# Moving the first head pair's key, value and query projections from the stage ahead of the attention loop into its side work

**Profile.** One profiled execution on the slowest core, in us unless ns is written; L12 is line 12 of the kernel. 1 busy time (PEld: TensorE's weight loads), 2 busy tenths in 40 slices (PEclk: granted clock), 3 DMA queues, 4 the chain that ended last, 5 costly groups with the idle time before them and its releaser, 6 DMA issues.

```text
span 1711.0 us, 30863 instructions; the slowest of 8 cores (1681.3 to 1711.0 us)
## 1 busy us (share of the span) xinstructions
PE 1398.4 (82%) x9715; PEld 570.3 (33%) x9715; DVE 1014.8 (59%) x1965; ACT 1230.6 (72%) x1348; POOL 138.5 (8%) x162
## 2 busy tenths in 40 slices
PE   0798787876686778887788797989999999778996
PEld 0344323322133333433233342433334333333332
DVE  2667468645773368766786548446565575822345
ACT  1576575867575878897678886778688877898881
POOL 2011100021011100000000200001010101100000
PEclk9987777788798999999899899999999999999999
DMA  9433430227379731222313533347143601004555
GB/s 200 136 99 100 52 59 20 55 87 141 77 151 163 140 65 41 63 53 44 93 32 75 114 60 53 37 54 78 29 61 31 78 5 53 27 29 157 173 191 209
DMA packets 193546, 144.78 MB, mean 85 GB/s; under 512 B 139885, under 2 KB 165485, under 8 KB 191954
## 3 DMA queue, kind: packets, MB, share of 16 engines
q0 software_dynamic: 76640, 51.02, 20.2%
q1 hardware_dynamic: 101152, 82.72, 17.1%
q10 hardware_dynamic: 15600, 9.08, 2.0%
HBM read 136.76 MB, written 46.79 MB: 107 GB/s over the span
## 4 chain that ended last, share of the span: by engine, by line
PE 45%; DVE 22%; issue 11%; ACT 10%; DMA 6%; SPq 2%; another core or an unknown queue 1%; DVEq 1%; ACTq 1%
PE PS L768 9%; ACT pt L1527 8%; PE PB L790 7%; PE PA L790 7%; PE PG L667 3%; PE PS L713 3%; DVE r_q L816 3%; PE PG L652 3%; PE PG L461 2%; PE PG L433 2%; PE PG L412 2%; DMA mt_scr<-FA 2%; DVE r_s L818 2%; SPq L1581 2%; DMA a_scr<-bx 1%
## 5 line engine op out<-in xcount | busy, mean ns | idle before, releaser
L1527 ACT ACTIVATE pt<-PS 128x1024 bf16<-128x1024 f32 x1024 | 1019.9, 1026 | 314.4 <-PE PS L768 281.0
L790 PE MATMUL PA<-pt,vt 64*128 64x512 bf16 x2048 | 560.9, 396 | 36.0 <-DVE osb L867 33.9
L790 PE MATMUL PB<-pt,vt 64*128 64x512 bf16 x2048 | 561.6, 397 | 5.4 <-remote 5.3
L768 PE MATMUL PS<-qt,kt 64*128 64x512 bf16 x2048 | 420.5, 399 | 88.6 <-ACT pt L1527 84.4
L790 PEld LDWEIGHTS PA<-pt,vt 64*128 64x128 bf16 x2048 | 195.0, 98 | 139.1 <-issue 66.6
L768 PEld LDWEIGHTS PS<-qt,kt 64*128 64x128 bf16 x2048 | 111.9, 95 | 349.9 <-issue 297.1
L790 PEld LDWEIGHTS PB<-pt,vt 64*128 64x128 bf16 x2048 | 193.5, 98 | 94.6 <-issue 23.8
L816 DVE CAST r_q<-PG 128x512 bf16<-128x512 f32 x112 | 76.8, 686 | 114.5 <-PE PG L412 74.7
L412 PE MATMUL PG<-ckv,wk 128*128 128x512 bf16 x256 | 81.9, 429 | 27.8 <-DVE r_q L816 26.6
L433 PE MATMUL PG<-wv,ckv 128*128 128x128 bf16 x1024 | 78.6, 229 | 8.5 <-DVE vt L843 7.6
L433 PEld LDWEIGHTS PG<-wv,ckv 128*128 128x128 bf16 x1024 | 64.6, 103 | 42.7 <-issue 41.1
(11 more groups left out here) (242 smaller groups left out, 1651.4 us busy)
## 6 DMA issues: line engine op xcount, KB each, us to landing
FA<-x SPq DMA_DIRECT2D x32, 512.0 KB, 3.5
bx<-x SPq DMA_DIRECT2D x32, 256.0 KB
sg_scr<-osb SPq DMA_DIRECT2D x32, 256.0 KB, 2.1
a_scr<-bx SPq DMA_DIRECT2D x32, 256.0 KB, 2.5
mt_scr<-FA SPq DMA_DIRECT2D x32, 256.0 KB, 7.6
FA<-fw POOLq DMA_DIRECT2D x32, 256.0 KB, 4.6
FA<-fw POOLq DMA_DIRECT2D x8, 1024.0 KB, 8.4
FA<-sg_scr SPq DMA_DIRECT2D x16, 512.0 KB, 4.0
```

The costliest lines, as they stand in the source:

```text
L768: m = e.matmul(sb_[:, h * 512:(h + 1) * 512], kt[64 * h:64 * h + 64, p % 2, kc * 128:(kc + 1) * 128], qt[64 * h:64 * h + 64, p % 2, qb * 5 ...
L790: m = e.matmul(PB if h else PA, vt[r, p % 2, k, 64 * h:64 * h + 128], pt[r, k % RING, h * 512:(h + 1) * 512], start=(k + cross == 0), stop ...
L1527: e.activation(pt[:, i % RING, :], s_bank(i), AF.Exp, scale=0.125).then_inc(sem["a_ex"], 1)
```

**Timings so far.**

- time, median of 3 runs: 1706.23 us (1704.09 to 1717.02)
- profiled execution, its own time: 1712.56 us
- span of its slowest core (core 3): 1711.0 us (others 1681.3 to 1701.7)
- TensorE busy: 1398.4 us (82%)
- ScalarE busy: 1230.6 us (72%)
- VectorE busy: 1014.8 us (59%)
- loop's exponentials (L1527): 1024 of 1026 ns, 1019.9 us
- granted TensorE clock of core 3: 0.920 mean; 0.71 to 0.81 from 80 to 260 us

**Computes.**

```python
def _L0_attn_ref(x, ...):                      # 16 heads of 64, latent width 512
    h = layernorm(x) * ln_scale + ln_bias
    c_q = h @ w_down_q.T                       # 1024 -> 512
    c_kv = h @ w_down_kv.T
    q = heads(c_q @ w_up_q.T); k = heads(c_kv @ w_up_k.T); v = heads(c_kv @ w_up_v.T)
    q, k = rope(q), rope(k)
    attn = softmax(q @ k.T / 8)                # 4096 keys
    return (attn @ v) @ w_out.T + x

xn = layernorm(x)
s = _L0_attn_ref(xn, ...)
g = silu(_L0_ffn_ref(xn, ...))                 # top 511 tokens: attention and a 4096-wide MLP
return x + s * g
```

**Modification.** Before, the walk over the tiles makes keys and values of blocks 0 to 5 and queries of blocks 0 to 3 of the first pair, and `head()` makes keys and values of blocks 6 and 7 in the loop's first 8 side steps. After, the walk makes keys and values of blocks 0 and 1 and queries of block 0; `head()` makes keys and values of blocks 2 to 7 and then queries of blocks 1 to 3, in 30 side steps. Eleven turns move (4 of keys, 4 of values, 3 of queries), and all side work behind them comes 22 steps later.

```diff
--- before.py
+++ after.py
@@ -27,7 +27,7 @@
 NKC = S // 128
 NU = NP * NQB
 NS = NU * NKC
-HEAD = NBLK - 2
+HEAD = 2
 RING = 8
 QUADS = NKC // 4
 BIG = float(2 * S)
@@ -676,6 +676,8 @@
             for b2 in range(HEAD, NBLK):
                 yield from k_turn(0, b2)
                 yield from v_turn(0, b2)
+            for qb in range(1, NQB):
+                yield from q_turn(0, qb)
 
 
         nc_ = 0
@@ -721,7 +723,7 @@
                 if j == 0:
                     for _ in k_turn(0, b2):
                         pass
-                elif j == 1 and b2 < NQB:
+                elif j == 1 and b2 == 0:
                     for _ in q_turn(0, b2):
                         pass
                 elif j == 2:
@@ -1365,7 +1369,7 @@
                 yield True
 
         def head():
-            for _ in range(2 * (NBLK - HEAD)):
+            for _ in range(2 * (NBLK - HEAD) + NQB - 1):
                 yield False
                 yield True
```

**After the run.** Change in run time: +2.2%.

The changed kernel takes 1745.98 us (median of 4 runs, 1739.56 to 1746.52) against 1705.16 us of the kernel before on the same chip: ratio 1.0216, 95% interval 1.0183 to 1.025. It is slower by 2.2%; whether by more than 2% the interval leaves open.

What follows compares the result with a forecast made beforehand. Ahead of the loop it took TensorE and the keys' round trip to set the pace, then ScalarE for 12 tiles and TensorE for three. The terms, -21 + 8 = -13 us from 1706, gave 1694 us, range 1681 to 1708.

Steps and rivals of the forecast that it cites:

- the term for the loop: In the loop: 22 side steps added at the front, taken up near the end, 22 x 0.37 = 8 us given back.
- the keys' round trip: Ahead of the loop: without moved key turns ScalarE bounds 12 tiles, about 3.45 us each; 21 us less with the query turn.
- no new wait: In the loop: keys come six steps ahead of their use, so no new wait is expected.
- The way to the other side: Loop longer bound by TensorE at lowered clock, feed-forward delay reaching output stage: 29 us against 12 us gained, 1723 us.

Runs made afterwards that it cites:

- Both edits together: The changed kernel with mask steps 10 apart and the base output's work of units 4 to 7 done in later units: 1714.1 and 1718.8 us.

**Why the prediction was wrong.**

The prediction was a gain: 21 us ahead of the loop, 8 us given back in it, 1694 us. Measured was a loss of 41 us, 1746 us.

**The step that failed** is the term for the loop. It put the delay of all later side work by 22 steps at 22 x 0.37 = 8 us and new waits at nothing. The runs showed 52 us more in steps 128 to 256 and 17 us more in steps 832 to 896, and a kernel that was only delayed, with nothing moved, lost 50 us.

**Main cause.** The change delays all side work by 22 steps, and among it a chain of transfers whose length is set by time, not by steps: the mask's eight rounds of gather, transpose and four stores. This train takes 115 us before and 124 us after the change from its second to its last transpose, but 66 attention steps pass in it before and only 49 after. The 17 missing steps have to be made elsewhere at 1.47 us each (375.3 us for the next 256 steps), 25 us, and the train is 9 us longer: by this estimate 34 of the 52 us that steps 128 to 256 lost. The shift is the cause and the moved projections are not: with 22 empty side steps added to the kernel before and nothing moved, the kernel took 1757.5 us and these steps 264.5 us (216.5 before, 268.5 after the change). With all projections moved and only the shift mostly undone, it took 1717.8 us, and the steps 228.3 us, 12 us more than before the change.

**Why the steps are missing.** The projections of the next pair act as a spacer between the mask's rounds. They come in a portion of 40 steps at each pair's first step, 128, and the shift carried more of the feed-forward part's empty waiting steps behind that mark. These used the portion up by step 181 instead of 197, and then the rounds stood 6 steps apart, 9 us at 1.47 us, where these rounds took 15 to 19 us and a round takes 18 to 21 us on average (105 to 124 us for six, in all runs). Placing them 10 steps apart brought 61 steps into the train and took 21.5 us off the stretch; that is 3.9 us of a shorter train and 12 x 1.47 = 18 us of steps.

**The base output takes part.** Its loads and stores are issued from the same queue as the mask's stores, and VectorE's copies of the output banks wait for them. Without that work in the stage the train took 105.4 us instead of 123.7, and the stretch 34.8 us less; that is 18.3 us of a shorter train and 11 x 1.47 = 16 us of steps, the same working as above. Both edits together gave 40.8 us, not the sum of 56.3, so they remove mostly the same standing time (here the working gives 49, too much by 8). In the changed kernel steps 216 to 224 alone take 31 us, 7.5 us with the base output away; but the train's last round ends in them, so most of this is already counted in the train.

**The other 18 us** stand around the train, and the traces show where. From step 128 to the train's start 14 steps took 38.7 us before and 42 steps 86.2 us after, so the 28 steps that are new there cost 1.70 us each and not 1.47. From its end to step 256, 48 steps took 60.7 us before and 37 take 52.5 us after, so the 11 steps fewer gave back 8.2 us and not 16. The kernel that was only delayed has 86.8 and 53.2 us there, so this too comes with the shift; no run splits it by cause.

**Each term of the prediction.**
- That the tiles ahead of the loop lose the keys' round trip and become bound by ScalarE, worth 21 us: right in its mechanism. The first exponential starts 23.0 us earlier (median of the cores), and ScalarE is busy for 36.9 of 38.0 us there. A late tile takes 3.17 us; 3.45 had been forecast, and it was 4.8 to 5.0 before. That the number fits is in part luck: it was worked out from core 3, which before the change stood at the lowered clock of 0.81 (16 matmuls in 4.20 us, 3.45 us on core 4), and on core 3 the gain was 38 us.
- That the added side work costs 22 x 0.37 = 8 us: steps 0 to 128 take 9.4 us more, and a step with this work 1.26 us where 1.33 had been forecast. That 9.4 is near 8 is in part luck, because 22 empty steps with nothing moved cost these steps 3.5 us already. The term failed as the sum of all that the loop would give back. It prices a step by what work it holds, 1.33 us with side work and 0.96 without, and takes for granted that a delayed piece of work costs the same wherever it lands. A stage that waits for transfers has no price by the step.
- That no new wait was to be expected, because keys are made six steps ahead of use: right for the keys, and too narrow. The new waits belong to work that the diff does not touch: the mask's transfers and the base output's, and VectorE's last work.
- The way to the other side that was named, TensorE's lowered clock for longer and the feed-forward part reaching the output stage, 1723 us: not what happened. Its last side step moved from 843 to 863 (counted from the program) and the output stage begins at 940, before and after. What the delay met was a boundary of units at step 867, where VectorE's last 30 us of work held up the copies of the output banks: +17.4 us in steps 832 to 896. With the shift undone these steps took 71.9 us, as before (71.0). Starting only that last work 14 steps later took 9 us off.
- The clock was lower in the lossy stretch (0.74 of full speed after, 0.93 before, 500 to 600 us on core 3), but TensorE also stood idle for more of it. With the shift mostly undone and the projections still moved it was 0.86 there. Nothing here shows the clock as a cause of its own, and no run separated it.

In sum, by the medians of the cores: -23.0 us ahead of the loop, then +9.4 (steps 0 to 128), +52.0 (to 256), -4.7 (to 832), +17.4 (to 896) and -7.7 (to the end), +43.1 us; the time of the slowest core, without a profile, moved by 41 us. The -7.7 us are no gain of the change: they come from a granted clock of 0.81 on cores 0 and 1 in the profiled execution of the kernel before. On cores 4 to 7, which had no such stretch, the loss is 52.0 us.

**What to carry to other kernels.**

Where side work is placed by a count of steps, a shift moves everything behind it, and the question is what each delayed piece meets: a train of dependent transfers takes its time whatever the steps do, so count the steps that pass in it before and after, not the cost of the work that was moved. List the places where the order restarts (a new portion of filler work, a unit boundary with its bank copies) and see which delayed piece now straddles one. It may help to take a long in-order wait off the loop's engines, or to give it a filler that does not depend on the same count; no run here tried either as a whole. And before a profile's rows go into a forecast, compare its cores: the rows used here came from a core at a lowered clock.

**What the runs showed of the hardware.**

- The stores to `mt_scr`, 256 KB each in runs of 32 floats (128 bytes), took 7.6 us from issue to landing before and 8.7 us after the change; the base output's stores of the same 256 KB, in runs of 2 KB, 2.1 us. The Trainium skill, page "DMA: Bandwidth & Descriptors", section "Why small descriptors are slow (HBM only)", states a fixed cost of about three cycles per packet and 32 bytes of metadata per operation; the trace agrees in direction, by a factor of 3.6 before the change, which no run here splits into causes (the mask's four stores of a round are also issued back to back).
- A store of the base output that waits behind those of the mask lands late: 5.3 us of the chain at 578 us are `a_scr<-bx`, which takes 2.5 us in the median. The same page, section "Issuing engines are not separate DMA queues", says that all transfers run on the same 16 engines and interleave. The train's 123.7 us falling to 105.4 us without the base output fits that; here both also come from one issuing queue, so no run separates the two.
- The same part of the program ran at another granted clock in another execution: from 80 to 120 us, where the two kernels still do nearly the same work, core 3 had 0.81 before (TensorE busy 38.6 of 40 us) and 1.00 after (34.0 of 40 us), core 0 had 1.00 and 0.96. On core 3 the first exponential therefore moved by 38 us and on the median core by 23; a single core's gain in one profiled execution would have been read too high.
- Besides 0.5 and 1 the clock records of the kernel before hold the value 0.8125, so its 0.81 is not a mixture of the other two. It held two of a die's four cores at a time: cores 2 and 3 from about 62 to 374 us of their spans, and cores 0 and 1 from about 1537 us almost to their end. Steps 896 to 1023 took 167 us under it and 148.4 us without. None of the other seven profiled executions shows it, and what sets it off was not tested.
